# A transposed attention input: loaded and normalised by GpSimd instead of transposed by TensorE

**Profile.** The page is one execution under the profiler, slowest core; times in us unless marked ns, Lnnn a source line. Parts: engine busy times, 40 slices in busy tenths (PEclk is TensorE's granted clock), DMA queues, the critical chain, the costliest instruction groups (busy, mean ns, idle before and its releaser), DMA issues.

```text
span 460.5 us, 7962 instructions
## 1 busy us (share of the span) xinstructions
PE 439.2 (95%) x2310; PEld 367.8 (80%) x2310; DVE 361.7 (79%) x1084; ACT 329.8 (72%) x591; POOL 214.7 (47%) x190
## 2 busy tenths in 40 slices
PE   5789899999999999999999999999999999999894
PEld 4677778888888888888888888888888888887683
DVE  5766897888879787888878788797878878787625
ACT  4546577787787777777776778787777877867763
POOL 2526235472643547363454636354454725435343
PEclk9989999999999999999999999999999999999998
DMA  8010000101001010101001010100201010000101
GB/s 313 20 48 23 1 25 0 47 24 48 23 25 45 0 46 23 46 23 45 23 0 55 13 46 23 46 23 0 68 0 46 24 46 1 18 31 0 46 1 46
DMA packets 20102, 15.88 MB, mean 34 GB/s; under 512 B 1008, under 2 KB 17648, under 8 KB 19824
## 3 DMA queue, kind: packets, MB, share of 16 engines
q1 hardware_dynamic: 19792, 15.41, 10.2%
q10 hardware_dynamic: 288, 0.21, 0.2%
HBM read 7.48 MB, written 4.19 MB: 25 GB/s over the span
## 4 chain that ended last, share of the span: by engine, by line
PE 84%; DVE 7%; issue 3%; ACT 3%; POOL 1%; DMA 1%; POOLq 0%; DVEq 0%; ACTq 0%
PE ps_h L963 45%; PE ps_z L963 17%; PE ps_att L920 3%; PE ps_att L941 3%; PE ps_z L894 3%; PE ps_att L931 3%; PE ps_z L905 2%; PE ps_att L933 2%; PE ps_att L912 2%; PE ps_att L894 2%; DVE gate L681 1%; DVE h_a L687 1%; DVE stats L595 1%; DMA x_in<-in_x 1%; DVE xs L623 1%
## 5 line engine op out<-in xcount | busy, mean ns | idle before, releaser
L453 ACT ACTIVATE h_g<-ps_h,scales 128x512 f32<-128x512 f32 x127 | 87.2, 687 | 55.6 <-PE ps_h L963 55.1
L302 POOL TENSOR_TENSOR hc_lo<-h_g,hc_hi 128x512 fp32r<-128x512 f32 x47 | 60.5, 1287 | 99.0 <-ACT hc_hi L455 71.2
L963 PE MATMUL ps_h<-hb_hi,w_hi 128*128 128x512 f32 (+1 forms) x256 | 101.8, 398 | 1.7 <-ACT hc_hi L455 1.7
L963 PE MATMUL ps_h<-ha_lo,w_hi 128*128 128x512 f32 x256 | 100.5, 393 | 1.2 <-DVE ha_lo L610 0.8
L963 PE MATMUL ps_h<-ha_hi,w_hi 128*128 128x512 f32 x256 | 101.6, 397 | 0.0
L963 PE MATMUL ps_h<-hb_lo,w_hi 128*128 128x512 f32 (+1 forms) x256 | 99.4, 389 | 0.0
L296 POOL TENSOR_TENSOR rstd<-var_eps,neg_half 128x4 f32<-128x4 f32 x63 | 63.7, 1011 | 49.2 <-DVE var_eps L607 46.1
L610 DVE TENSOR_TENSOR ha_lo<-h_a,ha_hi 128x512 fp32r<-128x512 f32 x61 | 54.1, 887 | 18.3 <-ACT ha_hi L441 18.3
L302 POOL TENSOR_TENSOR hb_lo<-h_g,hb_hi 128x512 fp32r<-128x512 f32 x48 | 61.7, 1286 | 11.2 <-ACT hb_hi L455 11.2
L441 ACT ACTIVATE ha_hi<-h_a 128x512 fp32r<-128x512 f32 x64 | 40.6, 635 | 28.6 <-DVE h_a L687 28.6
L963 PEld LDWEIGHTS ps_h<-ha_lo,w_hi 128*128 128x128 f32 x256 | 48.1, 188 | 12.0 <-DVE ha_lo L610 1.8
(11 more groups left out here) (124 smaller groups left out, 757.8 us busy)
## 6 DMA issues: line engine op xcount, KB each, us to landing
x_in<-in_x SPq DMA_DIRECT2D x16, 256.0 KB, 2.7
x_late<-x SPq DMA_DIRECT2D x15, 256.0 KB, 2.4
out<-result SPq DMA_DIRECT2D x15, 256.0 KB, 2.6
w_raw<-in_ffn_w SPq DMA_DIRECT2D x2, 1024.0 KB, 8.3
w_raw<-in_ffn_w SPq DMA_DIRECT2D x1, 512.0 KB, 5.3
w_raw<-in_ffn_w SPq DMA_DIRECT2D x1, 256.0 KB, 9.4
out<-result SPq DMA_DIRECT2D x2, 128.0 KB, 1.8
table<-in_table ACTq DMA_DIRECT2D x1, 193.5 KB, 2.8
```

Source lines behind the costliest of these rows:

```text
L302: nc.gpsimd.tensor_tensor(lo[:, m, :], h_g[m][:], hi[:, m, :].bitcast(F32), ALU.subtract).then_inc(lo_done, 1)
L453: nc.scalar.activation(h_g[m][:], ps_h[m % 2][:], ACT.Gelu, scale=s_m).then_inc(done, 1)
L963: return nc.tensor.matmul(out, w, half if exact else half.bitcast(F32), start=start, stop=stop)
```

**Old kernel.**

| what | value |
|---|---|
| time, median of 3 runs (lowest to highest) | 462.32 us (462.3 to 463.11) |
| time of the profiled execution, and its span | 462.35 us, 460.5 us |
| TensorE busy | 439.2 us, 95% of the span |
| VectorE, ScalarE, GpSimd busy | 79%, 72%, 47% |
| TensorE busy between 220 and 270 us | 50.00 of 50 us, granted clock 1.00 |
| chain of work that ended last | TensorE 84%, VectorE 7%, ScalarE 3%, all others less |
| load of one x tile, 256 KB, issue to landing | 2.7 us |
| DMA rate over the span | 34 GB/s |

**Reference program.**

```python
# x: (8, 1024, 128) f32
def attn(x, Wq, bq, Wk, bk, Wv):
    q, k, v = x @ Wq.T + bq, x @ Wk.T + bk, x @ Wv.T
    D[i, j] = GAMMA ** (i - j) if i >= j else 0        # GAMMA = 0.96875
    return ((q @ k.T) * D) @ v
def ffn(x):                                            # 128 -> 512 -> 512 -> 512 -> 128, ternary weights
    h = silu(lin1(x)) * lin2(x)
    h = gelu(linh1(h)); h = gelu(linh2(h))
    return lin3(h)
x = x + layernorm(attn(layernorm(x)))
x = x + layernorm(ffn(layernorm(x)))
```

**Modification.** The host also passes x transposed, tile by tile, as `xT_dram`. From tile number 3 on `xs_transposed` and `xsT_copied` are gone. SyncE loads the transposed tile into `xT`. The two normalising numbers of each token (the inverse root, and minus mean times inverse root) lie in `norm0`, tokens on partitions; SyncE writes them with a strided transfer of single elements to a row in DRAM, waits for it, and loads that row into all 128 partitions of `rows`. GpSimd then multiplies `xT` by the first row and adds the second, which gives `xsT`. This runs three tiles ahead, between GpSimd's low parts 0 and 1 of the second hidden layer. VectorE's small operation that makes the second number now stands ahead of `ffn_stats`. `xs` is still made by ScalarE, since other products need it.

```diff
+        LOADED = 3
@@ SyncE
+            def load_transposed(tile):
+                if loaded(before(tile)):
+                    wait(sp, xsT_done, count(before(tile)))
+                sp.dma_start(xT[:], xT_dram[tile[0] * 2 + tile[1]]).then_inc(xT_loaded, 16)
+
+            def spread_rows(tile):
+                wait(sp, xs_bias, count(tile) - 2)
+                if loaded(before(tile)):
+                    wait(sp, rows_in, count_loaded(before(tile), 16))
+                sp.dma_start(rows_of_tokens, norm0[:].rearrange("p k c -> p (k c)"), allow_slow_non_contiguous=True).then_inc(rows_out, 16)
+                wait(sp, rows_out, count_loaded(tile, 16))
+                wait(sp, xsT_done, count(before(tile)))
+                sp.dma_start(rows[:].rearrange("p k t -> p (k t)"), rows_dram.to_broadcast([P, 2 * TOK])).then_inc(rows_in, 16)
...
             with sp.Fori(1, TILES // 2 - 2) as q:
                 load((q + 1, 1))
+                load_transposed((q + 1, 1))
+                spread_rows((q + 1, 1))
                 keep_x1((q, 0))
                 store((q - 1, 1))
                 load((q + 2, 0))
+                load_transposed((q + 2, 0))
+                spread_rows((q + 2, 0))
                 keep_x1((q, 1))
                 store((q, 0))
@@ GpSimd
                 if i == 0:
                     wait(pool, xs_done, count(before(tile)))
-                nc.gpsimd.tensor_tensor(rstd[:, i, :], var_eps[:, i, :], neg_half[:], ALU.pow).then_inc(ln_rstd[i], 1)
+                    if loaded(before(tile)):
+                        wait(pool, rows_out, count_loaded(before(tile), 16))
+                out = norm0[:, 0, :] if i == 0 else rstd[:, i, :]
+                nc.gpsimd.tensor_tensor(out, var_eps[:, i, :], neg_half[:], ALU.pow).then_inc(ln_rstd[i], 1)
...
+            def xT_normed(tile):
+                wait(pool, xT_loaded, count_loaded(tile, 16))
+                wait(pool, rows_in, count_loaded(tile, 16))
+                nc.gpsimd.tensor_tensor(xT[0:P - 1, :], xT[0:P - 1, :], rows[0:P - 1, 0, :], ALU.mult).then_inc(xT_scaled, 1)
+                wait(pool, xT_scaled, count_loaded(tile))
+                wait(pool, scores_ps, count(before(tile)))
+                nc.gpsimd.tensor_tensor(xsT[0:P - 1, :], xT[0:P - 1, :], rows[0:P - 1, 1, :], ALU.add).then_inc(xsT_done, 1)
...
@@ GpSimd body
                 gelu_low(tile, 0, 2)
+                if not is_number(tile, TILES - 3):
+                    xT_normed(after(ahead2))
                 gelu_low(tile, 1, 2)
                 inverse_root(ahead2, 1)
@@ ScalarE body
                 gelu(tile, 2, 1)
-                xsT_copied(ahead2)
                 x2T_rounded(ahead1)
@@ VectorE body
                 x2_normed(ahead1)
+                if ahead3 is not None:
+                    xs_scaled_mean(ahead3)
                 ffn_stats(behind)
                 x2T_low(ahead1)
-                if ahead3 is not None:
-                    xs_scaled_mean(ahead3)
@@ TensorE
             def queries(tile):
                 wait(pe, xsT_done, count(tile))
+                if loaded(tile):
+                    wait(pe, silu_done, count(before(before(tile)), K))
+                    wait(pe, r_done, count(before(tile)))
...
             def outer_products(tile):
...
+                wait(pe, xs_done, count(tile))
@@ TensorE body
                     x2_transposed(ahead1)
-                    xs_transposed(ahead2)
                     hidden_layer(tile, 3, 1)
                     queries(ahead2)
@@ host
+        "xT": a["attn_x"].reshape(batch * seq // TOK, TOK, d).transpose(0, 2, 1),
```

More of the change, by code:

```diff
@@ L41, in decay_tables, with sandwich @@
     return table.astype(np.float32)
-def sandwich(nc, x_dram, table_dram, attn_w_dram, ffn_w_dram, scales_dram, out_dram, hidden):
+def sandwich(nc, x_dram, xT_dram, table_dram, attn_w_dram, ffn_w_dram, scales_dram, out_dram, hidden):
     K = hidden // P
@@ L60, in sandwich @@
     out_tiles = out_dram.rearrange("(t c p) h -> t p c h", c=CHUNKS, p=P)
+    rows_dram = nc.dram_tensor("rows", (1, 2 * TOK), F32, kind="Internal").ap()
+    rows_of_tokens = rows_dram.rearrange("o (k c p) -> p (o k c)", k=2, c=CHUNKS)
     with ExitStack() as ctx:
@@ L97, in sandwich @@
         xsT = sb("xsT", [P, TOK])
+        xT = sb("xT", [P, TOK])
+        rows = sb("rows_all", [P, 2, TOK])
         y = sb("y", [P, TOK])
@@ L120, in sandwich @@
         neg_mr = sb("neg_mr", [P, 2, CHUNKS])
+        norm0 = sb("norm0", [P, 2, CHUNKS])
         ps_att = [bank(f"ps_att{i}") for i in range(2)]
@@ L147, in sandwich @@
         xs_done, xsT_ps, xsT_done = sem("xs_done"), sem("xsT_ps"), sem("xsT_done")
+        xT_loaded, rows_out, rows_in, xT_scaled = sem("xT_loaded"), sem("rows_out"), sem("rows_in"), sem("xT_scaled")
         y_ps, y_done = sem("y_ps"), sem("y_done")
@@ L206, in low_done, with count_loaded, loaded @@
             return (by_dve, count(tile)) if m == K - 1 else (by_pool, count(tile, K - 1, m + 1))
+        def count_loaded(tile, per=1):
+            q, b = tile
+            return q * (2 * per) + (b * per + per - LOADED * per)
+        def loaded(tile):
+            return not isinstance(tile[0], int) or tile[0] * 2 + tile[1] >= LOADED
         def wait(eng, semaphore, value):
@@ L261, in _ @@
             load((1, 0))
+            load_transposed((1, 1))
             keep_x1(t0)
             load((1, 1))
+            spread_rows((1, 1))
             load((2, 0))
+            load_transposed((2, 0))
+            spread_rows((2, 0))
             keep_x1(t1)
@@ L395, in xs_normed @@
                     last = nc.scalar.activation(xs[b][:, c, 0:P - 1], x_in[b][:, c, 0:P - 1], ACT.Identity,
-                                                bias=neg_mr[:, 0, c:c + 1], scale=rstd[:, 0, c:c + 1])
+                                                bias=norm0[:, 1, c:c + 1], scale=norm0[:, 0, c:c + 1])
                 last.then_inc(xs_done, 1)
@@ L623, in xs_normed @@
                     last = nc.vector.tensor_scalar(xs[b][:, c, 0:P - 1], x_in[b][:, c, 0:P - 1], mean_var[:, 0, c, 0:1],
-                                                   rstd[:, 0, c:c + 1], sub, mult)
+                                                   norm0[:, 0, c:c + 1], sub, mult)
                 last.then_inc(xs_done, 1)
@@ L705, in xs_scaled_mean @@
                 wait(dve, ln_rstd[0], count(tile))
-                nc.vector.scalar_tensor_tensor(neg_mr[:, 0, :], mean_var[:, 0, :, 0], -1.0, rstd[:, 0, :], mult, mult).then_inc(xs_bias, 1)
+                nc.vector.scalar_tensor_tensor(norm0[:, 1, :], mean_var[:, 0, :, 0], -1.0, norm0[:, 0, :], mult, mult).then_inc(xs_bias, 1)
             def ffn_bias(tile):
```

**Estimate beforehand.** The prediction took TensorE to bound the steady tiles: 462.3 us, less 5.7 for transposes removed in 13 tiles, plus 0.5 for stretched VectorE operations, gives 457.1 us, range 455.4 to 465.

**Effect.** The kernel now needs 7.2% more time.

The changed kernel takes 495.58 us (median of 4 runs, 493.77 to 499.21) against 462.4 us before: a ratio of 1.0716, 95% interval 1.0691 to 1.074. The span went from 460.5 to 493.2 us.

What follows compares the result with a forecast made beforehand.

Steps and rivals of the forecast that it cites:

- The saving: Four transposes leave TensorE, 0.44 us a tile in 13 of 16 tiles: 5.7 us, all on the path setting the end.
- the price of the store: SyncE's store of 1024 single elements to DRAM: no row priced it, estimated 4 to 6 us, with about 7 us left.
- The broadcast: Load of the DRAM row into all partitions: 512 KB, priced at 5.3 us like a weight load.
- The window: From the inverse root's end at 231.95 to about 245.2 us: some 12.5 us for both transfers in the shortened tile.
- a chance of 0.22 for slower: Probability given to a slower kernel, beside 0.70 for faster and 0.08 for no change.
- The way to a slower kernel: Store over 7 us, GpSimd waits, low part 1 and attention's root come 2 us late in 13 tiles: about 477 us.
- the path of the forecast: In the slower case, late low part 1 and attention's inverse root on GpSimd make TensorE wait for x2.
- the sum: Whole kernel: 462.3 us less 5.7 for the transposes plus 0.5 for stretched VectorE operations gives 457.1 us.
- GpSimd's own work: Two operations, 2.6 us a tile, fit the 3.83 us gap between low parts 0 and 1; 0.5 us charged for VectorE.

**Why the prediction was wrong.**

The prediction forecast 457.1 us, faster; the changed kernel takes 495.58 us, 7% slower.

**The main cause is the store of 1024 single elements of 4 bytes, 9.7 us on average and up to 11.1 where the prediction needed it under 7.** With the same 4 KB stored in 128 runs of 32 bytes, and nothing else altered for any engine, the store took 1.4 us and the kernel 459.57 us in place of 495.58. The kernel before, measured beside it, took 463.11 us, so that run is 0.8% faster than the kernel before. The packets under 512 B went from 1008 before to 14944 with the single elements: (14944 - 1008) / 13 = 1072 a tile, 1024 of them the elements; contiguous it is 3296. The Trainium skill, "DMA: Bandwidth & Descriptors", section "Rules for kernel authors", says that a last dimension that is not contiguous becomes one descriptor per element; the packet counts agree.

**The saving was right.** The prediction took 0.44 us of a saturated TensorE in 13 tiles, 5.7 us. With the transposes gone and almost nothing in their place the kernel took 457.45 us against 463.11 us, and a steady tile 26.08 us against 26.52.

**The step that failed is the price of the store.** The prediction had no row for it and estimated 4 to 6 us, with an x tile's 2.7 us named beside it. That load has runs of 512 bytes, and its time says little of 1024 writes of 4 bytes. The broadcast was priced fairly (5.3 us forecast, 4.5 measured). The window was also counted too long: the prediction gave the two transfers 12.5 us from the end of the inverse root, but VectorE's operation for the second number comes between, and the store went out 1.3 us after that end (251.63 against 250.34 us). Store and broadcast together took 251.63 to 266.4, 14.8 us, where 11.2 us were to be had. A chance of 0.22 for slower was too small, since the whole forecast hung on a number without a row.

**The way to a slower kernel was named, but with too small a price.** The prediction had GpSimd wait in order, the attention's inverse root come late, and 477 us from 2 us of lateness. GpSimd waited 46.2 / 13 = 3.6 us per tile. With the wait for the rows taken away and both transfers left as slow as they were, the kernel took 465.17 us, so this wait is worth 29.9 us of span. In the steady tiles TensorE did not stand for x2, which was the path of the forecast, but for the last low part of the gated layers, which stands on VectorE behind the residual that needs the root. And in the tile looked at it paid twice: after an idle time of 2.55 us the granted clock was 0.52 between 273.3 and 276.0 us, the level of 1.2 GHz, and seven matmuls started 0.43 us apart, not 0.23: 1.4 us more. Over the whole span, against the run with the store in 128 runs, TensorE was idle 25.1 us longer (47.4 and 22.3 us) and busy 11.1 us longer with the same 2258 matmuls (445.8 and 434.7 us), at a mean granted clock of 0.974 and not 0.993.

**The start was not in the sum.** SyncE issues in order and waits for each store. In the run that left the wait for the rows out, the first store held back the load of the x tile behind it to 70.54 us, from 66.28 us with the short store; VectorE waited 5.43 us for that tile, and the kernel stayed 6.3 us behind from there on. That the late load is the cause is read from the timeline. Putting that load ahead of the store did not settle it (464.31 us, where 458.5 to 460.5 were expected): the load had to wait for its buffer, so the store went out 9.1 us later, and the next tile's inverse root then waited 4.70 us for the single buffer of the normalising numbers, which the store still read.

**GpSimd's own work was cheap where it stood, and only there.** The prediction saw a gap of 3.83 us for 2.6 us of work and charged 0.5 us in all; with the rows on time, GpSimd's work and the transfers cost 1.8 us of span (457.0 against 455.2 us without them). Moved behind the inverse root, where GpSimd has no gap, the two operations made low part 2 late, TensorE waited for it in 12 tiles, 11.5 us in all, and the kernel took 480.95 us, although the rows were waited for only once.

By spans the loss splits like this: 460.5 before, less 5.3 for the transposes, plus 1.8 for GpSimd's work and the transfers, plus 6.3 at the start, plus 29.9 for the wait for the rows is 493.2 us. Each term is the difference of two runs, so the sum closes by construction; how they would split in another order was not measured.

**What to carry to other kernels.**

Count the elements of a transfer before its bytes: here the same 4 KB took 1.4 us in 128 pieces and 9.7 us in 1024. Where a forecast hangs on such a term and no row has it, the range must hold both sides of the deadline. When work is put into a gap of an in-order engine, look up what stands behind it and how much slack that has: the arrival of its data is a deadline for all of it. A queue that waits for a transfer, and a buffer that the transfer still reads, are two more things that it holds. And an issue that is moved ahead in an in-order queue brings its own wait with it.

**What the runs showed of the hardware.**

- A store to DRAM of 4 KB from 128 partitions took 1.4 us as 128 runs of 32 bytes and 8.8 to 11.6 us (median 10.8) as 1024 runs of 4 bytes, in the run that did not await the rows.
- That store did no harm to the steady tiles while only SyncE waited for it: 26.14 us a tile, (368.51 - 133.23) / 9, as with the contiguous one, (362.22 - 126.95) / 9.
- GpSimd's operation on 127x512 took 1.29 us, and 1.71 to 1.75 us beside some of VectorE's; VectorE's low part took 1.34 us and not 0.69 beside one of GpSimd's. The Trainium skill, "SBUF — State Buffer", section "SBUF: two separate sides", has a port pair that a VectorE operation with two SBUF inputs and a GpSimd operation that reads SBUF both need, and that the one that starts first holds for its whole instruction; the trace agrees in that both directions of the delay occur.
